# Two Chebyshev layers of a graph network: deeper buffers, normalisation two batches at a time on ScalarE, and fifteen unread products per batch on TensorE

## The chip, the core and the metric

One core of one Trainium2 chip runs the whole kernel. The time is device microseconds of one execution. A core has TensorE (PE, with its weight loads as PEld), VectorE (DVE), ScalarE (ACT), GpSimd (POOL) and SyncE (SP). Each has its own queue of instructions, executed in order; they wait for one another by semaphores.

## What is computed

A graph of 50000 nodes and 50000 edges, sorted by target node, goes through four graph layers, each followed by a layer norm of the sum with its input. The change is in the first of them, a Chebyshev convolution applied twice:

```python
def _cheb_norm(edge_index, edge_weight, n):
    deg = segment_sum(edge_weight, src, num_segments=n)
    dinv = where(deg > 0, rsqrt(maximum(deg, 1e-12)), 0.0)
    return -dinv[src] * edge_weight * dinv[dst]

def _cheb_conv(x, edge_index, w_norm, W0, W1, b):
    tx1 = segment_sum(w_norm[:, None] * x[src], dst, num_segments=x.shape[0])
    return x @ W0 + tx1 @ W1 + b

h = relu(_cheb_conv(x, edge_index, w_norm, W0_1, W1_1, b1))
x = layernorm(x + _cheb_conv(h, edge_index, w_norm, W0_2, W1_2, b2))
```

All rows have 64 float32 features.

## The kernel before

`build` runs set-up stages, then `window_cheb` twice, then `window_filter`, `attention` and `transformer`. The stages follow one another, with the queues emptied between them.

`window_cheb` cuts the 50000 nodes into 500 tiles of S = 100 nodes and takes U = 5 tiles as a batch, so there are WB = 100 batches. The edges into a tile lie in a window of K = 128 edges. For a batch:

- GpSimd gathers the source rows of each tile with one indirect DMA (L1111, in the class `Gather`), from a table of rows already multiplied by `dinv`. There are two buffers `rows`, and a gather for batch b waits for the sums of batch b - 2.
- VectorE writes a one-hot matrix of edges against nodes, times the edge weight, for each tile: `hot` (L1306), two buffers.
- TensorE multiplies rows by one-hots, which gives the transposed sums `pA` (L1257, here called the sums), and transposes the input rows, `pX` (L1247). ScalarE copies both to SBUF, `xT` (L1283) and `aT` (L1289). TensorE then makes the two products `pB` (xT by W0, with the bias as one more row, L1266) and `pC` (aT by W1, L1270).
- VectorE combines them: `z` = pB - pC x dinv (L1314, L1315). In layer 1 it writes two outputs, relu(z) and relu(z) x dinv. In layer 2 it adds `left`, the input of the network (L1325), takes mean and variance by tile (L1142 to L1148, in the class `Norm`), waits for ScalarE's square root (L1163), and normalises the batch before (L1156, L1158).

All operands are float32, and a product of float32 is two instructions on TensorE (a group of five tiles counts ten). The order is made by `stagger`: a list of bodies, each with the number of batches that it runs ahead. On TensorE it is sums of b, transposes of b + 1, products of b. On VectorE it is one-hots of b + 1, combination of b, and in layer 2 the normalisation of b - 1. ScalarE copies the sums of b and the transposes of b + 1, and issues the load of `xin` for b + 3; SyncE issues stores and, in layer 2, the loads of `left`. TensorE, VectorE, ScalarE and SyncE run this as a loop over two batches; GpSimd's is written out.

`keep_busy` (L1343) is used by `window_filter` alone, three times three per batch: a bf16 product of a 128 x 128 by a 128 x 512 tile of ones, into a bank `pF` that nobody reads.

Of the kernel before, what the change touches and what calls it, by code (L numbers as in the profile page):

```python
# [21 lines left out]
U32 = mybir.dt.uint32  # L22
# [8 lines left out]
D = 64  # L31
# [1150 lines left out]

def window_cheb(k, xs, table, w0, w1, bias, outs, skip=None):


    nc, a, sb, sem, ps = k.nc, k.a, k.sb, k.sem, k.ps
    with k.stage() as ctx:
        g = Gather(k, ctx, table)
        norm = Norm(k, ctx)
# [7 lines left out]
        z = sb(ctx, "z", [S, 2, U, D])  # L1197
        y = [sb(ctx, "y", [S, 2, U, D]) for o in outs]
        pX = [ps(ctx, "pX", [D, SU]) for _ in range(2)]
        pA = [ps(ctx, "pA", [D, SU]) for _ in range(2)]  # L1200
        pB = ps(ctx, "pB", [S, U * D])
        pC = ps(ctx, "pC", [S, U * D])
        names = ("s_w", "s_v", "s_xT", "s_xTs", "s_aTs", "s_hot", "s_B", "s_Bused", "s_y", "s_one", "s_v2", "s_leftused")
        s_w, s_v, s_xT, s_xTs, s_aTs, s_hot, s_B, s_Bused, s_y, s_one, s_v2, s_leftused = (sem(ctx, n) for n in names)
        s_in = [sem(ctx, "s_in") for _ in range(2)]
        s_left = [sem(ctx, "s_left") for _ in range(2)]
        s_out = [sem(ctx, "s_out") for _ in range(2)]
        with nc.Block() as block:

            @block.sync  # L1210
            def _(sp):
# [4 lines left out]
                def load(b, h, r):  # L1216
                    if started(r):
                        sp.wait_ge(s_leftused, b - 1)
                    sp.dma_start(left[:, h, :, :], nodes(skip, b)).then_inc(s_left[h], 16)

                def store(b, h, r):
                    sp.wait_ge(s_y, b + 1)
                    for t, o in zip(y, outs):
                        sp.dma_start(nodes(o, b), t[:, h, :, :]).then_inc(s_out[h], 16)
# [7 lines left out]
            @block.gpsimd  # L1232
            def _(pool):
                g.pool(pool)

            @block.tensor
            def _(pe):
                pe.wait_ge(s_w, 48)
                pe.wait_ge(s_one, 1)

                def turn_x(b, h, r):
                    pe.wait_ge(s_in[h], r * 16 + 16)
                    if started(r):
                        pe.wait_ge(s_xTs, b - 1)
                    pe.sem_inc(k.s_pe, 1)
                    for u in range(U):
                        ins = pe.transpose(pX[h][:, u * S:(u + 1) * S], xin[:, h, u, :], k.ident[0:S, 0:S])  # L1247
                    ins.then_inc(s_xT, 1)

                def gathered(b, h, r):  # L1250
                    pe.wait_ge(s_hot, b + 1)
                    if started(r):
                        pe.wait_ge(s_aTs, b - 1)
                    g.landed(pe, h, r)
                    pe.sem_inc(k.s_pe, 1)
                    for u in range(U):
                        ins = pe.matmul(pA[h][:, u * S:(u + 1) * S], g.rows[:, h, u, :], hot[:, h, u, :], start=True, stop=True)  # L1257
                    ins.then_inc(g.s_used, 1)

                def products(b, h, r):  # L1260
                    pe.wait_ge(s_xTs, b + 1)
                    if begun(b):
                        pe.wait_ge(s_Bused, b)
                    pe.sem_inc(k.s_pe, 1)
                    for u in range(U):
                        pe.matmul(pB[:, u * D:(u + 1) * D], xT[:, h, u * S:(u + 1) * S], wx[:, :], start=True, stop=True)  # L1266
                    pe.wait_ge(s_aTs, b + 1)
                    pe.sem_inc(k.s_pe, 1)
                    for u in range(U):
                        ins = pe.matmul(pC[:, u * D:(u + 1) * D], aT[:, h, u * S:(u + 1) * S], wa[:, :], start=True, stop=True)  # L1270
                    ins.then_inc(s_B, 1)
                stagger(pe, WB, (0, gathered), (1, turn_x), (0, products))

            @block.scalar
            def _(act):
                def load(b, h, r):
                    act.dma_start(xin[:, h, :, :], nodes(xs, b)).then_inc(s_in[h], 16)

                def copy_x(b, h, r):
                    act.wait_ge(s_xT, b + 1)  # L1280
                    if started(r):
                        act.wait_ge(s_B, b - 1)
                    act.activation(xT[0:D, h, :], pX[h][:, :], ACT.Copy).then_inc(s_xTs, 1)  # L1283

                def copy_agg(b, h, r):
                    act.wait_ge(g.s_used, b + 1)
                    if started(r):
                        act.wait_ge(s_B, b - 1)
                    act.activation(aT[:, h, :], pA[h][:, :], ACT.Copy).then_inc(s_aTs, 1)  # L1289
# [6 lines left out]
            def _(dve):  # L1296
                dve.memset(xT[D:D + 1, :, :], 1.0).then_inc(s_one, 1)
# [1492 lines left out]
```

## Time and profile before

| | us |
|---|---|
| three runs | 5268.87, 5296.99, 5311.64 |
| median | 5296.99 |
| the profiled execution | 5272.4 |
| its span, first to last instruction | 5267.2 |
| TensorE busy, whole kernel | 4370.4 (83%) |
| VectorE busy | 3648.7 (69%) |
| GpSimd busy | 3147.3 (60%) |
| ScalarE busy | 1513.9 (29%) |
| mean granted clock of TensorE | 0.614 |

The granted clock is a share of 2.4 GHz: 1.00 is 2.4 GHz and 0.50 is 1.2 GHz, the two levels that appear. The shares are means over eight stages with different limits, so the stretches of the two layers have to be read by themselves. In a timeline a row is a start, a duration, an engine, a line and an operation, with the output and the inputs; rows of the same kind are merged, with their number behind an x. The ends of products are modelled, so the distance between two starts says more than a duration. In brackets stands the idle time before the row and what ended it.

### The profile page before, as it was taken

How to read it: one execution, taken by the hardware profiler on the slowest of the kernel's cores; microseconds unless marked ns; L12 is line 12 of the kernel's file. 1: busy time of each engine (PE TensorE's matmuls, PEld its weight loads, DVE VectorE, ACT ScalarE, POOL GpSimd, SP SyncE). 2: the span in 40 equal slices, each digit the busy share in tenths (PEclk: the TensorE clock that was granted, in tenths of full speed). 3: DMA queues.
4: the chain of work that ended last, by engine and by line, in shares of the span. 5: the costliest groups of instructions: out<-in, count | busy, mean ns of one | idle time of the engine just before them, and what ended most of it. 6: DMA issues, size and time to landing. Idle time of an engine off the chain costs nothing. (4 is left out here: it accounts for less than half of the span.)

```text
span 5267.2 us, 73410 instructions
## 1 busy us (share of the span) xinstructions
PE 4370.4 (83%) x20253; PEld 3529.5 (67%) x20253; DVE 3648.7 (69%) x10281; ACT 1513.9 (29%) x3557; POOL 3147.3 (60%) x2805
## 2 busy tenths in 40 slices
PE   7938999989898799996677774988888988888872
PEld 4517888978888677775667764766666666666661
DVE  8854444467777577775677774377777777777786
ACT  0001111111111177774233333223222322232221
POOL 0016777766666577775777773355656555665643
PEclk9965555555555599998555555555555555555555
DMA  4033444433333355554334332211111111111100
GB/s 103 0 112 70 86 87 85 86 74 79 79 79 79 65 111 114 113 115 93 87 92 95 94 94 51 44 29 40 32 37 37 38 34 37 36 37 36 37 20 12
DMA packets 776394, 348.92 MB, mean 66 GB/s; under 512 B 664079, under 2 KB 723179, under 8 KB 773639
## 3 DMA queue, kind: packets, MB, share of 16 engines
q1 hardware_dynamic: 441027, 197.74, 15.5%
q0 software_dynamic: 82112, 84.18, 8.1%
q10 hardware_dynamic: 253000, 64.01, 5.5%
q8 instruction: 109, 1.79, 0.1%
q14 instruction: 146, 1.20, 0.1%
HBM read 255.81 MB, written 89.86 MB: 66 GB/s over the span
## 5 line engine op out<-in xcount | busy, mean ns | idle before, releaser
L1111 POOL DMA_INDIRECT rows<-scaled,w_src x1000 | 958.8, 959 | 408.6 <-issue 302.7
L1697 POOL DMA_INDIRECT rows<-x,w_src x500 | 566.9, 1134 | 191.4 <-issue 150.9
L2114 PE MATMUL pY<-wyv,rowsT 67*128 67x387 f32 x1000 | 665.1, 816 | 0.0
L2053 POOL DMA_INDIRECT rows<-x,w_src x500 | 556.8, 1114 | 142.5 <-issue 140.4
L2060 POOL TENSOR_TENSOR cen<-cen,gamma 100x1280 f32<-100x1280 f32 x75 | 255.4, 3406 | 646.5 <-DVE cen L2367 646.5
L1435 POOL DMA_INDIRECT rows<-x,w_src x500 | 477.3, 955 | 190.2 <-issue 123.0
L2137 PE MATMUL pO<-vw,hot 128*100 128x192 f32 x1000 | 428.2, 530 | 74.7 <-DVE vw L2329 68.8
L1257 PE MATMUL pA<-hot,rows 128*64 128x100 f32 x2000 | 375.8, 373 | 97.3 <-DVE hot L1306 68.5
L2301 DVE TENSOR_TENSOR prod<-pY,xd 128x390 f32<-128x390 f32 x250 | 140.4, 561 | 440.9 <-ACT value L2199 440.9
L2114 PEld LDWEIGHTS pY<-wyv,rowsT 67*128 67x128 f32 x1000 | 316.1, 322 | 152.2 <-issue 138.9
L1289 ACT ACTIVATE aT<-pA 64x500 f32<-64x500 f32 x200 | 116.4, 582 | 1016.3 <-PE pA L1257 1008.6
L2138 PE MATMUL pO<-ws,xT 65*100 65x192 f32 x1000 | 407.3, 509 | 0.0
L1257 PEld LDWEIGHTS pA<-hot,rows 128*64 128x64 f32 x2000 | 319.0, 222 | 126.4 <-issue 119.5
L1270 PE MATMUL pC<-wa,aT 64*100 64x64 f32 x2000 | 373.7, 368 | 0.0
L1266 PE MATMUL pB<-wx,xT 65*100 65x64 f32 x2000 | 357.2, 364 | 0.0
L1266 PEld LDWEIGHTS pB<-wx,xT 65*100 65x100 f32 x2000 | 352.8, 284 | 0.5 <-issue 0.5
L1270 PEld LDWEIGHTS pC<-wa,aT 64*100 64x100 f32 x2000 | 336.8, 271 | 22.7
L1306 DVE TENSOR_SCALAR hot<-iota_s,w_rel,w_weight 128x100 f32<-128x100 f32 x1000 | 273.2, 356 | 97.7 <-DVE y L1158 45.7
L2105 PEld LDWEIGHTS pD<-xg,hotT 100*128 100x128 f32 x1000 | 246.9, 320 | 136.1 <-issue 134.2
L1710 PE MATMUL pE<-er,hotT 100*128 100x1 f32 x1000 | 216.4, 348 | 127.7 <-DVE hotT L1818 127.6
L2137 PEld LDWEIGHTS pO<-vw,hot 128*100 128x100 f32 x1000 | 244.7, 274 | 107.2 <-DVE vw L2329 83.5
L1710 PEld LDWEIGHTS pE<-er,hotT 100*128 100x128 f32 x1000 | 212.1, 324 | 134.0 <-DVE hotT L1818 102.9
(289 smaller groups left out, 8912.0 us busy)
## 6 DMA issues: line engine op xcount, KB each, us to landing
hotT<-rel_rows SPq DMA_DIRECT2D x100, 500.0 KB
stackT<-in_edge_T_dram SPq DMA_DIRECT2D x500, 56.0 KB
rows<-x,w_src POOLq DMA_INDIRECT x1500, 3.4
rows<-scaled,w_src POOLq DMA_INDIRECT x1000, 2.5
xin<-in_x_dram ACTq DMA_DIRECT2D x100, 125.0 KB
hidden<-y SPq DMA_DIRECT2D x100, 125.0 KB
scaled<-y SPq DMA_DIRECT2D x100, 125.0 KB
xin<-hidden ACTq DMA_DIRECT2D x100, 125.0 KB
```

What stands on the lines that cost most here:

```text
L1111: pool.indirect_dma_start(self.rows[:, h, u, 0:D], None, self.table, bass.IndirectOffsetOnAxis(ap=self.k.w_src[:, t:t + 1].bitcast(U32), a ...
L1257: ins = pe.matmul(pA[h][:, u * S:(u + 1) * S], g.rows[:, h, u, :], hot[:, h, u, :], start=True, stop=True)
L1266: pe.matmul(pB[:, u * D:(u + 1) * D], xT[:, h, u * S:(u + 1) * S], wx[:, :], start=True, stop=True)
L1270: ins = pe.matmul(pC[:, u * D:(u + 1) * D], aT[:, h, u * S:(u + 1) * S], wa[:, :], start=True, stop=True)
L1306: ins = dve.tensor_scalar(hot[:, h, u, :], k.iota_s[:, :], k.w_rel[:, t], k.w_weight[:, t], ALU.is_equal, ALU.mult)
L1435: pool.indirect_dma_start(rows[:, b % RB, u, :], None, x, bass.IndirectOffsetOnAxis(ap=k.w_src[:, t:t + 1].bitcast(U32), axis=0)).then_inc ...
L1697: pool.indirect_dma_start(rows[:, b % RB, u, :], None, x, bass.IndirectOffsetOnAxis(ap=k.w_src[:, t:t + 1].bitcast(U32), axis=0)).then_inc ...
L1710: ins = pe.matmul(pE[b % 2][:, u:u + 1], hotT[:, b % 2, u * K:(u + 1) * K], er[:, b % 2, u:u + 1], start=True, stop=True)
L2053: pool.indirect_dma_start(rows[:, q % RQ, u, 0:D], None, x, bass.IndirectOffsetOnAxis(ap=k.w_src[:, t:t + 1].bitcast(U32), axis=0)).then_i ...
L2114: ins = pe.matmul(pY[p % 2][:, i, 0:Y3 + HD], rowsT[:, t // Q % 2, t % Q, :], wyv[:, :], start=True, stop=True)
L2137: pe.matmul(pO[:, i * HD:(i + 1) * HD], hot[:, p // UP % 2, t % UT, :], vw[:, p % 2, i, :], start=True, stop=False)
L2138: ins = pe.matmul(pO[:, i * HD:(i + 1) * HD], xT[:, t // Q % 2, t % Q, :], ws[:, :], start=False, stop=True)
```

## The change

`window_cheb` is written anew. It no longer uses `Gather` and `Norm`, and all loops are written out in full.

- `rows`, `xin` and `left` have four buffers instead of two, `hot` has three, and `z` holds two pairs of batches.
- TensorE's order is: transposes of b + 1, five products of ones, sums of b + 1, five products of ones, products of b, five products of ones. The sums now run a batch ahead of the products.
- SyncE loads `xin` and `left`, four batches ahead, in the order of its stores.
- VectorE makes the one-hots of b + 2 ahead of the combination of b. In layer 2 it computes variance and scales for two batches at once, and a shift, -mean x rstd.
- ScalarE normalises in layer 2, with five activations for a batch (scale and shift as operands), three batches behind the combination.

The diff, cut to what runs:

```diff
 def window_cheb(k, xs, table, w0, w1, bias, outs, skip=None):
+    RB, XB, GB = 4, 4, 2
+    STEPS = WB + GB + 2
...
-        hot = sb(ctx, "hot", [K, 2, U, S])
-        xin = sb(ctx, "xin", [S, 2, U, D])
-        left = sb(ctx, "left", [S, 2, U, D])
+        rows = sb(ctx, "rows", [K, RB, U, D])
+        hot = sb(ctx, "hot", [K, 3, U, S])
+        xin = sb(ctx, "xin", [S, XB, U, D])
+        left = sb(ctx, "left", [S, XB, U, D])
...
             def _(sp):
...
-                if skip is None:
-                    stagger(sp, WB, (0, store))
-                else:
-                    stagger(sp, WB, (2, load), (0, store))
+                for b in range(XB):
+                    load(b)
+                lag = 0 if skip is None else GB + 2
+                for b in range(WB + lag):
+                    if b + XB < WB:
+                        load(b + XB)
+                    if b >= lag:
+                        store(b - lag)
...
             def _(pool):
-                g.pool(pool)
+                for b in range(WB):
+                    if b >= RB:
+                        pool.wait_ge(s_A, b - RB + 1)
+                    for u in range(U):
+                        t = b * U + u
+                        pool.indirect_dma_start(rows[:, b % RB, u, :], None, table,
...
-                stagger(pe, WB, (0, gathered), (1, turn_x), (0, products))
+                turn_x(0)
+                gathered(0)
+                for b in range(WB):
+                    if b + 1 < WB:
+                        turn_x(b + 1)
+                        keep_busy(pe, pF, busy, 5)
+                        gathered(b + 1)
+                    keep_busy(pe, pF, busy, 5)
+                    products(b)
+                    keep_busy(pe, pF, busy, 5)
...
             def _(act):
-                stages = [(0, copy_agg), (1, copy_x), (3, load)]
-                if skip is not None:
-                    stages.append((-1, lambda b, h, r: norm.root(act, h, b + 1)))
-                stagger(act, WB, *stages)
+                def normalise(b):
+                    g, i = b // GB, b % GB
+                    act.wait_ge(s_scale, g + 1)
+                    if b >= 2:
+                        act.wait_ge(s_out[b % 2], 16 * (b // 2))
+                    for u in range(U):
+                        n = i * U + u
+                        ins = act.activation(y[0][:, b % 2, u, :], z[:, g % 2, i, u, :], ACT.Identity, bias=shift[:, g % 2, n:n + 1], scale=rstd[:, g % 2, n:n + 1])
+                    ins.then_inc(s_y, 1)
+                for st in range(-1, STEPS):
+                    if 0 <= st + 1 < WB:
+                        copy_x(st + 1)
+                        copy_agg(st + 1)
+                    if skip is not None:
+                        if st % GB == 0 and GB <= st <= WB:
+                            root(st // GB - 1)
+                        if 0 <= st - GB - 1 < WB:
+                            normalise(st - GB - 1)
...
             def _(dve):
-                    stagger(dve, WB, (1, one_hots), (0, combine), (-1, finish))
+                one_hots(0)
+                one_hots(1)
+                for st in range(STEPS):
+                    if st + 2 < WB:
+                        one_hots(st + 2)
+                    if skip is not None and st % GB == 1 and GB < st <= WB + 1:
+                        scales((st - 1) // GB - 1)
+                    if st < WB:
+                        combine(st)
```

On TensorE, in the middle of a layer, the order was this (`pX` are transposes, `pA` sums, `pB` and `pC` products; the rows without tiles belong to the loop):

```order
L1257 MATMUL pA<-hot,rows 64x100 x5
L1242 ISA
L1247 MATMUL pX<-ident,xin 64x100 x5
L1266 MATMUL pB<-wx,xT 100x64 x5
L1270 MATMUL pC<-wa,aT 100x64 x5
```

and the same place is now:

```order
L1275 MATMUL pX<-ident,xin 64x100 x5
L1186 MATMUL pF<-busy 128x512 x5
L1284 MATMUL pA<-hot,rows 64x100 x5
L1186 MATMUL pF<-busy 128x512 x5
L1292 MATMUL pB<-wx,xT 100x64 x5
L1295 MATMUL pC<-wa,aT 100x64 x5
L1186 MATMUL pF<-busy 128x512 x5
```

Fifteen products of ones have come in, and the sums stand ahead of the products of the batch before.

On VectorE, in the middle of layer 2, a batch was (`hot` one-hots, `z` combination, `y` the normalised batch):

```order
L1306 TENSOR_SCALAR hot<-iota_s,w_rel,w_weight 128x100 x5
L1314 TENSOR_TENSOR z<-pC,w_dinv 100x320
L1315 TENSOR_TENSOR z<-pB,z 100x320
L1325 TENSOR_TENSOR z<-z,left 100x320
L1142 BN_STATS stats<-z 100x6 x5
L1146 BN_AGGR mv<-stats 100x2 x5
L1148 TENSOR_SCALAR var<-mv 100x5
L1156 RECIPROCAL rstd<-rstd 100x5
L1158 TENSOR_SCALAR y<-z,mv,rstd 100x64 x5
```

and in every second batch it is now:

```order
L1392 RECIPROCAL rstd<-rstd 100x10
L1393 SCALAR_TENSOR_TENSOR shift<-mv,rstd 100x10
L1368 TENSOR_TENSOR z<-pC,w_dinv 100x320
L1369 TENSOR_TENSOR z<-pB,z 100x320
L1379 TENSOR_TENSOR z<-z,left 100x320
L1382 BN_STATS stats<-z 100x6 x5
L1385 BN_AGGR mv<-stats 100x2 x5
L1388 TENSOR_SCALAR var<-mv 100x10
L1358 TENSOR_SCALAR hot<-iota_s,w_rel,w_weight 128x100 x5
```

The writes of `y` have left this engine, and the rows of ten columns serve two batches.

## Rows read from the trace of the kernel before

**Rows 1.** Busy time in a stretch: layer 1, then layer 2 (columns as headed).

```profile
core 0: us, PE busy (x) PEld busy (x) DVE busy (x) ACT busy (x) POOL busy (x), PEclk, DMA share, GB/s
426.20:1063.30 637.10, 615.12 (x3495) 567.08 (x3495) 303.57 (x886) 115.70 (x199) 475.93 (x494) 0.52 0.40 85
1078.60:1772.60 694.00, 625.01 (x3495) 574.30 (x3495) 546.07 (x2464) 128.10 (x298) 471.33 (x494) 0.51 0.36 77
```

**Rows 2.** Groups of instructions: GpSimd in layer 1, then in layer 2.

```profile
L1111 POOL DMA_INDIRECT rows<-scaled,w_src x494 | 476.0, 964 | 152.8 <-issue 152.8
...
L1111 POOL DMA_INDIRECT rows<-scaled,w_src x495 | 472.3, 954 | 212.5 <-issue 123.1 <-PE pA L1257 89.3
```

**Rows 3.** Timeline of TensorE in layer 1: first, middle and last batches.

```profile
426.24 1.90 PE L1257 MATMUL pA<-hot,rows 128*64 128x100 f32 x10 [3.17 <-issue]
...
574.48 1.90 PE L1257 MATMUL pA<-hot,rows 128*64 128x100 f32 x10 [0.74 <-DMA rows<-scaled,w_src]
...
580.74 1.93 PE L1257 MATMUL pA<-hot,rows 128*64 128x100 f32 x10
...
1057.64 1.93 PE L1257 MATMUL pA<-hot,rows 128*64 128x100 f32 x10
...
1061.35 1.93 PE L1270 MATMUL pC<-wa,aT 64*100 64x64 f32 x10
```

**Rows 4.** Timeline of layer 2: TensorE's first sums, VectorE's middle batch, TensorE's last batch.

```profile
1078.62 1.90 PE L1257 MATMUL pA<-hot,rows 128*64 128x100 f32 x10 [3.25 <-issue]
...
1404.74 0.49 DVE L1314 TENSOR_TENSOR z<-pC,w_dinv 100x320 f32<-100x320 f32 x1
...
1408.84 1.27 DVE L1158 TENSOR_SCALAR y<-z,mv,rstd 100x64 f32<-100x64 f32 x5
...
1411.66 0.49 DVE L1314 TENSOR_TENSOR z<-pC,w_dinv 100x320 f32<-100x320 f32 x1
...
1766.97 1.90 PE L1257 MATMUL pA<-hot,rows 128*64 128x100 f32 x10 [0.28 <-DVE hot L1306]
...
1770.66 1.93 PE L1270 MATMUL pC<-wa,aT 64*100 64x64 f32 x10
```

**Rows 5.** Waits in layer 2: who waited for whom, us in total, times, longest.

```profile
PE pA L1257 <- DVE hot L1306: 68.5, 97, 2.0
```

**Rows 6.** Timeline of TensorE in layer 1, a batch at the high clock.

```profile
694.42 1.04 PE L1257 MATMUL pA<-hot,rows 128*64 128x100 f32 x10 [0.35 <-DMA rows<-scaled,w_src]
695.40 0.62 PE L1247 MATMUL pX<-ident,xin 100*64 100x100 f32 x5
695.85 1.02 PE L1266 MATMUL pB<-wx,xT 65*100 65x64 f32 x10
696.80 1.09 PE L1270 MATMUL pC<-wa,aT 64*100 64x64 f32 x10
```

**Rows 7.** Timeline of TensorE in the filter stage, products of ones cold, then warm.

```profile
1828.60 1.49 PE L1346 MATMUL pF<-busy 128*128 128x512 bf16 x3
1829.88 2.23 PE L1471 MATMUL pH<-w,soft 65*128 65x64 f32 x10
...
1846.37 0.81 PE L1346 MATMUL pF<-busy 128*128 128x512 bf16 x3
1847.02 1.23 PE L1471 MATMUL pH<-w,soft 65*128 65x64 f32 x10
```

**Rows 8.** Busy time in a stretch of the filter stage, before and after the clock rises.

```profile
1805.10:1839.20 34.10, 34.10 (x121) 22.81 (x120) 10.21 (x32) 10.60 (x16) 17.87 (x19) 0.50 0.32 71
1839.20:2440.00 600.80, 600.80 (x4096) 426.48 (x4096) 427.83 (x1714) 422.19 (x942) 443.48 (x465) 1.00 0.51 111
```

**Rows 9.** Timeline: the last statistics and normalisation of layer 2; five normalisations on ScalarE, filter stage.

```profile
1775.89 0.17 DVE L1148 TENSOR_SCALAR var<-mv 100x5 f32<-100x5 f32 x1
...
1778.16 1.21 DVE L1158 TENSOR_SCALAR y<-z,mv,rstd 100x64 f32<-100x64 f32 x5
...
2105.13 1.75 ACT L1527 ACTIVATE y<-z,shift,rstd 100x64 f32<-100x64 f32 x5
```

More of the change, by code:

```diff
@@ L1180, in newton_steps, with keep_busy @@
         pool.sem_inc(self.s_std, 1)
+def keep_busy(pe, bank, ones, n):
+    for _ in range(n):
+        pe.matmul(bank[:, :], ones[:, 512:512 + K], ones[:, 0:512], start=True, stop=True)
 def window_cheb(k, xs, table, w0, w1, bias, outs, skip=None):
     nc, a, sb, sem, ps = k.nc, k.a, k.sb, k.sem, k.ps
+    RB, XB, GB = 4, 4, 2
+    GT = GB * U
+    NG = WB // GB
+    STEPS = WB + GB + 2
     with k.stage() as ctx:
-        g = Gather(k, ctx, table)
-        norm = Norm(k, ctx)
-        hot = sb(ctx, "hot", [K, 2, U, S])
-        xin = sb(ctx, "xin", [S, 2, U, D])
-        left = sb(ctx, "left", [S, 2, U, D])
+        rows = sb(ctx, "rows", [K, RB, U, D])
+        hot = sb(ctx, "hot", [K, 3, U, S])
+        xin = sb(ctx, "xin", [S, XB, U, D])
+        left = sb(ctx, "left", [S, XB, U, D])
         xT = sb(ctx, "xT", [D + 1, 2, SU])
@@ L1313, in combine @@
                     dve.wait_ge(s_B, b + 1)
[L1314 to L1315 removed]
+                    if skip is not None and g >= 2:
+                        dve.wait_ge(s_y, (g - 1) * GB)
+                    link(dve.tensor_tensor(r, view(pC), dinv, ALU.mult))
+                    link(dve.tensor_tensor(r, view(pB), r, ALU.subtract))
                     dve.sem_inc(s_Bused, 1)
@@ L1322, in combine @@
+                        link(dve.scalar_tensor_tensor(y[1][:, b % 2, :, :], r, 0.0, dinv, ALU.max, ALU.mult))
                         dve.sem_inc(s_y, 1)
-                    else:
-                        dve.wait_ge(s_left[h], r * 16 + 16)
-                        c.link(dve.tensor_tensor(z[:, h, :, :], z[:, h, :, :], left[:, h, :, :], ALU.add))
-                        dve.sem_inc(s_leftused, 1)
-                        norm.first(dve, c.link, z[:, h, :, :], h)
-                    c.end()
@@ L1343, in keep_busy @@
-def keep_busy(pe, bank, ones, n):
-    for _ in range(n):
-        pe.matmul(bank[:, :], ones[:, 512:512 + K], ones[:, 0:512], start=True, stop=True)
+                        return
+                    dve.wait_ge(s_left[b % XB], 16 * (b // XB + 1))
+                    link(dve.tensor_tensor(r, r, left[:, b % XB, :, :], ALU.add))
+                    dve.sem_inc(s_leftused, 1)
+                    for u in range(U):
+                        ins = dve.bn_stats(stats[:, b % 2, u, :], r[:, u, :])
@@ new lines, in combine, with scales @@
+                    link(ins)
+                    for u in range(U):
+                        ins = dve.bn_aggr(mv[:, g % 2, i * U + u, :], stats[:, b % 2, u, :])
+                    link(ins)
+                    if i == GB - 1:
+                        dve.tensor_scalar(var[:, g % 2, :], mv[:, g % 2, :, 1], EPS, None, ALU.add).then_inc(s_var, 1)
+                def scales(g):
+                    dve.wait_ge(s_std, g + 1)
+                    link(dve.reciprocal(rstd[:, g % 2, :], rstd[:, g % 2, :]))
+                    dve.scalar_tensor_tensor(shift[:, g % 2, :], mv[:, g % 2, :, 0], -1.0, rstd[:, g % 2, :], ALU.mult, ALU.mult).then_inc(s_scale, 1)
```

135 lines of the change are left out of this document (66 added, 69 removed).

## The prediction

> **What bounds the kernel now.** I read the page's first two sections, then the busy time of each stretch, then the waits, then the timeline of single batches. The change touches only the two Chebyshev layers, which take 637 and 694 us on TensorE [rows 1] of a span of 5267 us. In both of them TensorE looks full, 615 of 637 us and 625 of 694, but at a granted clock of 0.52 and 0.51, which is the lower of its two levels, 1.2 GHz. The reader is to see that a busy engine at half its clock is not yet a bound, and to ask who else has a pace.
>
> Layer 1 has two paces side by side. GpSimd issues five gathers for a batch; one costs (476.0 + 152.8) / 494 = 1.273 us with its issue gap, five 6.37 us, and no gap of GpSimd in that stretch is put down to another engine [rows 2]. TensorE at 1.2 GHz needs 6.26 us for a batch without a wait (580.74 - 574.48). The layer's own pace is (1057.64 - 426.24) / 99 = 6.38 us [rows 3]: it is the gathers'. So more buffers and less waiting have nothing to win in layer 1.
>
> Layer 2 goes at (1766.97 - 1078.62) / 99 = 6.95 us a batch [rows 4]. Its gathers cost 0.954 us and, in the 404 gaps that are plain issue, 123.1 / 404 = 0.305 us: five are 6.29 us. GpSimd also waits 89.3 us for TensorE's sums, as it has two buffers only [rows 2]. TensorE waits 68.5 us for one-hots in 97 batches [rows 5]. The one-hots come late since VectorE is full in its own order: from one first z to the next, 1404.74 to 1411.66, it has 6.92 us of combination, statistics, normalisation (1.27 us) and one-hots [rows 4]. That is layer 2's bound, and the excess over the gathers' pace, 99 x (6.95 - 6.29) = 65 us, is all that buffers can win in this kernel.
>
> **The change, part by part.** *Buffers.* Rows, xin and left get four, one-hots three. In layer 1 that is worth nothing: the pace of the gathers hides it [rows 2, 3]. In layer 2 they remove the 89.3 us wait of GpSimd.
>
> *Normalisation to ScalarE, for two batches at once.* VectorE loses 1.27 us and half of its reciprocal and variance work per batch; its 6.92 us become about 5.6. ScalarE gains 1.75 us (the same five activations in the next stage, [rows 9]) on top of its two copies. Both end below 6.29 us. ScalarE's wait for the scales stands ahead of its next two copies, but those are wanted only a batch later: the sums run a batch ahead, so the copies have more than 6 us of cover, and nothing is charged. If the cover were gone, a late copy would cost TensorE what it is late, at most those 1.75 us a batch. The xin loads leave ScalarE's queue for SyncE's, where they stand behind the wait for a store; four buffers mean that they are issued four batches ahead, and they cost nothing.
>
> *The end of layer 2.* Now one normalisation follows another: from the last variance (1775.89 + 0.17) to the end of the last y (1778.16 + 1.21) are 3.3 us [rows 9], with two normalisations of 1.21 and 0.9 for roots and reciprocals. After the change the root of the last pair stands ahead of three batches' normalisation: half of the 0.9, and 3 x 1.75, are 5.7 us, **+2.4**.
>
> *The fifteen products of ones.* The kernel's next stage has the same instruction, nine times a batch. There the granted clock stood at 0.50 for the first 34 us of uninterrupted work and then at 1.00 for 601 us [rows 8]. In its rows three of them hold TensorE for 1829.88 - 1828.60 = 1.28 us at the low clock, 0.427 each, and for 1847.02 - 1846.37 = 0.65 us at the high one, 0.217 each [rows 7]. Fifteen cost 6.40 us cold and 3.25 us warm. They are queued in order, with nothing that lets TensorE skip them.
>
> *The real work of TensorE warm.* A few batches of layer 1 ran at the high clock. Sums took 695.40 - 694.42 = 0.98 us, transposes 0.45, the first products 0.95, and the second, of the same number of columns, I take at 0.95 [rows 6]: 3.33 us. The other bound is half of the cold 6.26, 3.13. I take 3.30, close to the rows that are really warm. So TensorE's batch is 3.30 + 3.25 = **6.55 us warm** (6.38 to 6.58), and 6.26 + 6.40 = 12.66 us cold.
>
> That is the heart of the matter: 6.55 is above both gather paces, 6.37 and 6.29. The fillers buy the high clock, halve the real work, and spend all that they bought. TensorE becomes the bound of both layers.
>
> A rule of the Trainium skill speaks against this ("TensorE: Matmul & The Clock Gate", "Back-to-back issue gap"): a sustained stream of weight load and matmul pairs is said to run at about 131 ns per matmul for 512 columns, less than the isolated gap of about 216 ns. By it fifteen fillers would take 2.0 us and TensorE 5.3 us, well under the gathers. The rows, which are of just such a stream, have 0.217 us, so here the trace disagrees with the page and the sum goes by the trace.
>
> *The cold start.* Each layer begins after a stretch without work for TensorE; the filter stage does so too and starts at 0.50 [rows 8], and means of 0.52 and 0.51 leave no room for warm starts here either [rows 1]. I take the filter stage's 34.1 us until the clock rises (bounds: no cold start at all, and one twice as long). In it TensorE makes 34.1 / 12.66 = 2.7 batches where 5.2 were due: 34.1 x (1 - 6.55 / 12.66) = 16.5 us lost per layer (0 to 33), and an engine that is itself the bound never wins them back.
>
> *Sum.* From the first sum to the end of the last products: the first two batches are apart by the gathers' 6.3 us, then 98 x 6.55 = 641.9, then the last batch's sums, products and the three groups of fillers that stand around them (1.0 + 1.1 + 1.9 + 1.1 + 1.1 + 1.9 = 8.1), and 16.5 cold: 672.8 us. Layer 1 has 1061.35 + 1.93 - 426.24 = 637.0 now: **+35.8**. Layer 2 has 1770.66 + 1.93 - 1078.62 = 694.0 [rows 3, 4]: **-21.2**. With the end of layer 2, +2.4, the change costs 17 us. The profiled execution took 5272.4 us (span 5267.2), which gives 5289; it lies 25 us below the median of the three runs, 5297, from which the same sum gives 5314. I predict between them, 5300 us: no difference that can be measured. Layer 1 slower, layer 2 faster.
>
> **Rivals.** *A, the gathers stay the bound.* If a warm batch of TensorE takes less than about 6.3 us (a filler under 0.2 us, or real work under 3.1), layer 1 keeps its 637 and layer 2 falls by 65. The cold starts cost 17 us each at first, of which a TensorE with slack wins a part back, say 10 left. Sum: -65 + 20 + 2 = -43, so 5229 on the profiled time, 5254 on the median; 5209 with no cold cost at all. For it: the halved 3.13, which gives 6.38, nearly there. Against it: the warm rows, and the transitions between fillers and float32 groups are already within them. By the figure of the Trainium skill above ("TensorE: Matmul & The Clock Gate", "Back-to-back issue gap") the time would come out here.
>
> *B, slower: the clock doesn't hold.* In both layers the engine is now over 90% busy and the clock yet stays low for most of the time, so being busy is not enough [rows 1]. If after its rise the clock is low for a fifth of the time, a batch takes 6.55 / (1 - 0.2 x 0.483) = 7.25 us, 200 batches +140, and the kernel 5430. It decides at 5 to 6% of low clock, which adds 0.18 us a batch and with the 17 us makes 1%. For it: float32 groups of up to 1.9 us stand between the fillers, longer than in the filter stage. Against it: the filter stage held 1.00 for 601 us with nine fillers a batch, and here there are fifteen, which is half of TensorE's warm time, with no gap in its work [rows 8].
>
> *C, the clock never rises.* 12.66 us a batch, +1220 us, some 6500. Nothing in the rows of the filter stage speaks for it.
>
> **Numbers.** The forecast 0.57 (its own range 5270 to 5335, from 6.45 to 6.58 us and 0 to 33 us cold per layer, and the two starting points), A 0.20, B 0.16, C 0.04, other 0.03. A change under 1%, 53 us, is what a measurement of this kernel can hardly tell from none. A lies across that line: half of it counts as faster, with a small part of the forecast's low end (0.14); B, C and the forecast's upper end are slower (0.24); 0.62 within 1%. The range that leaves out 2 in 10 reaches into A and half-way into B: 5235 to 5400.
>
> **What would show it.** TensorE's clock near 1.00 in both layers after 30 to 40 us of 0.50; first sums of neighbouring batches 6.5 to 6.6 us apart in both layers; fillers at 0.217 us; GpSimd now waiting for TensorE's sums in both layers, also in layer 1; VectorE with a gap ahead of every combination in layer 2; TensorE 673 us long in each. I am wrong if the pace is 6.3 to 6.4 with a GpSimd that waits for nothing (A), if stretches of 0.50 recur inside the layers (B), or if TensorE waits for a copy of ScalarE or for one-hots, which would be an order that I read wrongly.

## The result

Over 20 runs of each, the kernel before has a median of 5264.4 us and the changed one 5294.3 us. The ratio is 1.0063, with a 95% interval of 1.0033 to 1.0094: 17 to 49 us slower, and within 1%. (Executions in a slower state of the chip, one of these 40, are left out of ratios.) The forecast was +17 us and a median of 5300; the medians are 30 us apart.

The profiled execution of the changed kernel took 5282.66 us. Its page begins with the span, and its row of the granted clock shows where the change is:

```profile
span 5279.4 us, 73589 instructions
...
PEclk9968999999999889999555555665555555555555
```

Busy time in a stretch, layer 1 and layer 2, from the first sums to the end of the last products (columns as headed; before: [rows 1]):

```profile
core 0: us, PE busy (x) PEld busy (x) DVE busy (x) ACT busy (x) POOL busy (x), PEclk, DMA share, GB/s
427.80:1104.40 676.60, 675.67 (x4986) 462.09 (x4987) 296.18 (x881) 115.67 (x199) 474.42 (x494) 1.00 0.37 81
1121.20:1796.70 675.50, 675.44 (x4986) 461.99 (x4987) 409.35 (x1920) 290.26 (x730) 472.41 (x493) 1.00 0.36 80
```

Layer 1 went from 637 to 677 us and layer 2 from 694 to 676. The clock is 1.00, and TensorE is busy for all of both stretches.

Timeline of TensorE in the middle of layer 1, one batch:

```profile
900.07 1.07 PE L1284 MATMUL pA<-hot,rows 128*64 128x100 f32 x10
901.08 1.25 PE L1186 MATMUL pF<-busy 128*128 128x512 bf16 x5
902.17 1.02 PE L1292 MATMUL pB<-wx,xT 65*100 65x64 f32 x10
903.11 1.09 PE L1295 MATMUL pC<-wa,aT 64*100 64x64 f32 x10
904.14 1.25 PE L1186 MATMUL pF<-busy 128*128 128x512 bf16 x5
905.23 0.59 PE L1275 MATMUL pX<-ident,xin 100*64 100x100 f32 x5
905.66 1.25 PE L1186 MATMUL pF<-busy 128*128 128x512 bf16 x5
906.83 1.07 PE L1284 MATMUL pA<-hot,rows 128*64 128x100 f32 x10
```

From sums to sums are 906.83 - 900.07 = 6.76 us. The first warm sums of a layer and the last are 98 batches apart, and the mean over them is 6.760 us in both layers: nothing else makes itself felt.

GpSimd in layer 1, then in layer 2 (groups of instructions; before: [rows 2]):

```profile
L1262 POOL DMA_INDIRECT rows<-scaled,w_src x490 | 471.1, 961 | 172.8 <-issue 132.1 <-PE pA L1284 40.8
...
L1262 POOL DMA_INDIRECT rows<-scaled,w_src x496 | 475.4, 959 | 176.4 <-issue 133.6 <-PE pA L1284 42.8
```

In layer 1 GpSimd never waited for TensorE before. Now it does, 41 us.

To see where the profiled executions differ, I add up to one place, the filter stage's first products, which start at 1798.86 before and at 1825.25 after, +26.4 us. Layer 1's first sums start 1.6 later, layer 1 is 39.6 longer, the gap between the layers 1.5, layer 2 is 18.5 shorter, and the stretch up to the filter stage 2.3 longer. The span has grown by 12.2 only; the other -14 us fall in stages that the change does not touch, and of that size is the scatter between executions.

### The profile page after: what moved, and what is told of

It is laid out like the page before. It is cut to its first block and busy times, and to the rows that moved or that the text cites. A ratio compares the mean times of both kernels' runs of the same rounds, so it can differ in the third digit from the quotient of the medians.

```text
span 5279.4 us, 73589 instructions
## 1 busy us (share of the span) xinstructions
PE 4449.2 (84%) x23243; PEld 3284.6 (62%) x23243; DVE 3501.6 (66%) x9733; ACT 1679.0 (32%) x4007; POOL 3145.5 (60%) x2805
## 5 line engine op out<-in xcount | busy, mean ns | idle before, releaser
L1186 PE MATMUL pF<-busy 128*128 128x512 bf16 x3890 | 1001.8, 383 | 0.0
L2171 PE MATMUL pY<-wyv,rowsT 67*128 67x387 f32 x1000 | 645.3, 795 | 0.0
L1186 PEld LDWEIGHTS pF<-busy 128*128 128x128 bf16 x3890 | 350.2, 102 | 290.2 <-issue 5.5
L1368 DVE TENSOR_TENSOR z<-pC,w_dinv 100x320 f32<-100x320 f32 x200 | 98.3, 492 | 578.6 <-PE pC L1295 451.9
L1314 ACT ACTIVATE xT<-pX 64x500 f32<-64x500 f32 x200 | 116.2, 581 | 658.3 <-PE pX L1275 658.3
L2284 ACT ACTIVATE sq<-cen 100x1280 f32<-100x1280 f32 x100 | 127.0, 1270 | 518.1 <-DVE cen L2407 518.1
L2195 PEld LDWEIGHTS pO<-ws,xT 65*100 65x100 f32 x1000 | 273.1, 273 | 26.1
L2162 PE MATMUL pD<-xg,hotT 100*128 100x65 f32 x1000 | 229.1, 378 | 67.4 <-ACT xd L2250 67.2
L362 PE MATMUL deg<-oht,ohp 125*125 125x400 f32 x800 | 271.9, 503 | 16.5 <-DVE oht L339 16.5
```

The source lines that it names most:

```text
L362: ins = pe.matmul(deg[:, :], ohp[:, h, u, :], oht[:, h, u, :], start=isinstance(b, int) and b == 0 and u == 0, stop=False, skip_group_chec ...
L1186: pe.matmul(bank[:, :], ones[:, 512:512 + K], ones[:, 0:512], start=True, stop=True)
L2162: ins = pe.matmul(pD[:, i * W:(i + 1) * W], hotT[:, p // UP % 2, t % UT * K:(t % UT + 1) * K], xg[:, p // GP % XG, t % GT, :], start=True, ...
L2171: ins = pe.matmul(pY[p % 2][:, i, 0:Y3 + HD], rowsT[:, t // Q % 2, t % Q, :], wyv[:, :], start=True, stop=True)
L2195: ins = pe.matmul(pO[:, i * HD:(i + 1) * HD], xT[:, t // Q % 2, t % Q, :], ws[:, :], start=False, stop=True)
```

## The experiments

Each kernel was timed against the kernel before on the same chip. "Layer" is from the first sums to the end of the last products in the profiled execution, one for each kernel.

| | ratio, 95% | layer 1, us | layer 2, us |
|---|---|---|---|
| before | 1 | 637.0 | 694.0 |
| changed: fifteen | 1.0063 (1.0033 to 1.0094) | 676.6 | 675.5 |
| e1: twelve | 0.9899 (0.9855 to 0.9942) | 630.4 | 634.4 |
| e3: nine | 0.9900 (0.9858 to 0.9942) | 639.2 | 639.4 |
| e8: six | 0.9880 (0.9831 to 0.9930) | 641.3 | 632.4 |
| e2: none | 1.0000 (0.9968 to 1.0031) | 658.0 | 657.1 |
| e4: fifteen in one place | 1.0092 (1.0057 to 1.0127) | 684.1 | 684.0 |
| e5: twelve, two row buffers | 0.9868 (0.9818 to 0.9918) | 629.1 | 633.1 |
| e6: twelve, VectorE normalises | 0.9882 (0.9833 to 0.9931) | 629.6 | 629.2 |
| e7: before, with fifteen | 1.0125 (1.0086 to 1.0164) | 676.5 | 693.6 |
| e9: before, VectorE written out | 0.9931 (0.9898 to 0.9963) | 631.8 | 664.1 |
| e10: before, all written out | 0.9909 (0.9874 to 0.9945) | 633.0 | 666.0 |
| e11: e10, with nine | 0.9877 (0.9841 to 0.9912) | 632.2 | 642.9 |

**e1, e3, e8 and e2: how many products of ones.** Only their number changes:

```diff
-                        keep_busy(pe, pF, busy, 5)
+                        keep_busy(pe, pF, busy, 4)
                         gathered(b + 1)
-                    keep_busy(pe, pF, busy, 5)
+                    keep_busy(pe, pF, busy, 4)
                     products(b)
-                    keep_busy(pe, pF, busy, 5)
+                    keep_busy(pe, pF, busy, 4)
```

with 4 in e1, 3 in e3, 2 in e8 and 0 in e2.

> The changed kernel with twelve products of ones per batch, four in each of the three places. Theory: TensorE is the bound of both layers in the changed kernel, at 6.76 us a batch, of which the fillers are 15 x 0.217. Three fewer give 6.76 - 0.65 = 6.11 us, under the gathers' 6.29, so the pace of both layers is 6.3 us, each layer is about 632 us long, and the kernel is some 90 us faster than the changed one and 55 to 60 us faster than the one before: ratio about 0.989. Rival: the pace is set by the order of ScalarE and VectorE in the changed kernel (the wait for a store ahead of each normalisation); then the pace stays near 6.7 us in layer 2 and the ratio is above 0.998.

Measured: 0.9899, and the layers 630 and 634 us long. Groups of instructions of e1, GpSimd in layer 1, then in layer 2:

```profile
L1262 POOL DMA_INDIRECT rows<-scaled,w_src x477 | 455.2, 954 | 145.5 <-issue 145.5
...
L1262 POOL DMA_INDIRECT rows<-scaled,w_src x458 | 441.9, 965 | 139.7 <-issue 139.7
```

No wait for TensorE is left; all of GpSimd's gaps are its own. (0.954 + 0.305) x 5 = 6.30 us is the pace of the layer. Three fillers of 0.217 us each, taken away 200 times, would be 130 us if TensorE had gone on to bind; 87 us of it came, the rest is what lies under the gathers' pace. So the theory holds: in the changed kernel the fillers themselves are the bound. The rival, a pace set by ScalarE's waits for stores, falls.

> The changed kernel with nine products of ones per batch, three in each place. If the clock holds, TensorE needs 6.76 - 1.30 = 5.46 us, the gathers bind at 6.3 us and the time is that of the kernel with twelve (ratio 0.989). If the idle fifth of a microsecond per place lets the clock fall, a batch at 1.2 GHz takes 6.26 + 9 x 0.427 = 10.1 us and each tenth of the batches that is cold costs 200 x 0.1 x 3.8 = 76 us: slower than with fifteen from two tenths on.

> The changed kernel with six products of ones per batch, two in each place. Nine held the clock at 1.00. If six do, TensorE needs 6.76 - 1.95 = 4.8 us warm and the gathers bind, ratio 0.99. If they don't, a batch at 1.2 GHz takes 6.53 + 6 x 0.427 = 9.1 us, and the layers lie between 640 and 910 us by the share that is cold: ratio over 1.01 from an eighth of the time cold.

Measured: 0.9900 with nine and 0.9880 with six, in place of the losses that a falling clock would have brought. Busy time in layers 1 and 2 of e8:

```profile
428.70:1070.00 641.30, 483.25 (x4025) 380.99 (x4093) 297.47 (x881) 115.47 (x199) 482.70 (x494) 0.98 0.40 85
1086.90:1719.30 632.40, 485.23 (x4025) 381.76 (x4093) 408.18 (x1919) 283.53 (x728) 473.08 (x493) 0.98 0.39 85
```

TensorE works 483 us of 641 and has a clock of 0.98, its first cold microseconds included. Between twelve and six products of ones the intervals can't tell the times apart. Layer 1 is some 9 us longer in e3 and 11 in e8 than in e1, since its gathers are: 0.975 and 0.979 us each, against 0.954. The trace shows that this mean hides two kinds. In every kernel the median gather takes 0.95 us, and the means differ by how many take over 1 us: in layer 1 of e1 4 of 500, of e8 85, and 84 of those 85 overlap VectorE's write of the second output. How a gather is lengthened is plainer in layer 2, see e11.

> The changed kernel with no products of ones, all else kept. Theory: the gathers' 6.29 us a batch bind; TensorE at 1.2 GHz needs 6.26 us without waits and hardly disturbs them, so both layers run at 6.3 to 6.4 us a batch at a clock of about 0.5, and the ratio to the kernel before is 0.987 to 0.992: all the gain of the rewriting is in buffers and in the normalisation moved to ScalarE. Rival, the high clock is what the rewriting lives on: without it each batch shows TensorE's latency, the pace is above 6.6 us, and this kernel is over 1% slower than the one with twelve.

Measured: 1.0000. Neither expectation met it: it is no gain, and it is 1% above e1. Busy time of e2 in layers 1 and 2, and a batch of TensorE in its timeline:

```profile
427.50:1085.60 658.10, 653.82 (x3495) 577.57 (x3495) 295.89 (x882) 115.73 (x199) 492.46 (x494) 0.50 0.39 83
1102.20:1759.30 657.10, 653.78 (x3495) 577.54 (x3495) 409.94 (x1919) 288.12 (x733) 475.28 (x493) 0.50 0.38 82
```

```profile
801.78 1.93 PE L1292 MATMUL pB<-wx,xT 65*100 65x64 f32 x10
...
803.64 1.93 PE L1295 MATMUL pC<-wa,aT 64*100 64x64 f32 x10
...
805.50 1.04 PE L1275 MATMUL pX<-ident,xin 100*64 100x100 f32 x5
...
806.47 1.93 PE L1284 MATMUL pA<-hot,rows 128*64 128x100 f32 x10
...
808.33 1.93 PE L1292 MATMUL pB<-wx,xT 65*100 65x64 f32 x10
```

TensorE is the bound again, at 1.2 GHz: from first products to first products 808.33 - 801.78 = 6.55 us. I had taken the 6.26 us of the old order. They began behind a wait; the next batch of the kernel before, whose groups all follow without one, takes 6.30 us (580.74 to 587.04). In the new order the transposes hold TensorE for 0.97 us instead of 0.84 (806.47 - 805.50) and the first products for 1.86 instead of 1.74 (803.64 - 801.78); the sums and the second products take 1.86 in both. That is the whole difference of 0.25 us. In the kernel before, the first weight load of the first products begins 0.17 us ahead of the product, under the transposes; in e2 no group's does. That the groups of the new code wait for their semaphores at the first instruction may be the reason, and was not tested. So the high clock is worth 1% in this kernel (e1 against e2), because the new order at 1.2 GHz lies above the gathers' 6.3 us.

**e4: fifteen in one place.**

```diff
-                        keep_busy(pe, pF, busy, 5)
+                        keep_busy(pe, pF, busy, 15)
                         gathered(b + 1)
-                    keep_busy(pe, pF, busy, 5)
+                    keep_busy(pe, pF, busy, 0)
                     products(b)
-                    keep_busy(pe, pF, busy, 5)
+                    keep_busy(pe, pF, busy, 0)
```

> The changed kernel with all fifteen products of ones in one place, between the transposes and the sums of the next batch. Theory: the 0.21 us by which a batch (6.76) exceeds the 6.55 of the forecast are spent where float32 groups and fillers meet; with one place instead of three some 0.1 to 0.15 of it go, 6.61 to 6.66 us a batch, 20 to 30 us less than the changed kernel. Rival: they are in the groups themselves, then 6.76 stays. If the long float32 stretch lets the clock fall, stretches of 0.50 appear inside the layers and the time rises by over 1%.

Measured: 1.0092, layers of 684 us, a batch of 809.25 - 802.41 = 6.84 us. The expectation was a gain of 20 to 30 us, and it was wrong: TensorE's timeline in e4 is

```profile
802.41 1.07 PE L1284 MATMUL pA<-hot,rows 128*64 128x100 f32 x10
803.42 1.09 PE L1292 MATMUL pB<-wx,xT 65*100 65x64 f32 x10
804.44 1.09 PE L1295 MATMUL pC<-wa,aT 64*100 64x64 f32 x10
805.47 0.62 PE L1275 MATMUL pX<-ident,xin 100*64 100x100 f32 x5
805.92 3.40 PE L1186 MATMUL pF<-busy 128*128 128x512 bf16 x15
809.25 1.07 PE L1284 MATMUL pA<-hot,rows 128*64 128x100 f32 x10
```

Fifteen fillers take 3.33 us together, 0.222 each, about what they take in three places (1.09 + 1.09 + 1.17 = 3.35). The float32 groups have become longer, 3.51 us together instead of 3.41: the first products take 1.02 us here, where they took 0.94 behind fillers. In the changed kernel their first weight load begins 0.22 us ahead of the product, under the fillers (901.95, 902.17); here it begins with it. Ahead of the sums the fillers cover no load in either kernel. So the 0.2 us were not lost where fillers and groups meet: with one such place instead of three the batch got longer.

**e7: the fillers alone.** The kernel before, with a filler body in TensorE's order:

```diff
-                stagger(pe, WB, (0, gathered), (1, turn_x), (0, products))
+                def fill(b, h, r):
+                    keep_busy(pe, pF, busy, 5)
+                stagger(pe, WB, (0, gathered), (0, fill), (1, turn_x), (0, fill), (0, products), (0, fill))
```

> The kernel before with fifteen products of ones per batch and nothing else of the change: five behind the sums, five behind the transposes, five behind the products. Theory: they raise the clock and at the same time make TensorE the bound: layer 1 at about 6.7 us a batch, 670 us or more, as in the changed kernel. Layer 2 can't be faster than VectorE's 6.9 us and shows part of the fillers on top, 690 to 730 us. Ratio 1.007 to 1.015. Rival, the fillers are the good part of the change: ratio under 0.995.

Measured: 1.0125. Busy time in layers 1 and 2 of e7:

```profile
426.00:1102.50 676.50, 660.40 (x4891) 462.42 (x4992) 308.82 (x886) 115.57 (x199) 469.95 (x494) 1.00 0.37 80
1117.80:1811.40 693.60, 664.65 (x4891) 462.72 (x4992) 543.70 (x2464) 131.66 (x298) 474.99 (x494) 1.00 0.36 77
```

Layer 1 is 676.5 us, the changed kernel's 676.6: all of layer 1's loss is the fillers'. Layer 2 stays at 693.6, to be set against 694.0, at twice the clock: there TensorE did not bind before, and fifteen fillers fit beside what did.

**e5 and e6: what gave layer 2 its gain.** Both start from e1. e5 takes two of the four row buffers away:

```diff
-    RB, XB, GB = 4, 4, 2
+    RB, XB, GB = 2, 4, 2
```

> The kernel with twelve products of ones (e1), with two buffers for the gathered rows instead of four. The prediction said that in layer 2 the buffers remove GpSimd's wait of 89 us. If that wait was only VectorE's lateness passed on, it is gone without them: a gather lands 2.6 us after its issue and the sums take 1 us, together under the 6.3 us that the next five gathers take. Then layers of 630 to 636 us, as with four, and ratio 0.99. If depth itself pays, GpSimd waits for sums again and the layers are 640 us or more.

Measured: 0.9868, layers of 629 and 633 us. GpSimd waits for TensorE in neither. The second pair of row buffers is worth nothing here; the 89 us of waits before were another engine's lateness passed on. The third buffer of `hot`, which the new order needs, was not tried by itself.

e6 gives the normalisation back to VectorE:

```diff
-                        if 0 <= st - GB - 1 < WB:
-                            normalise(st - GB - 1)
...
-                lag = 0 if skip is None else GB + 2
+                lag = 0 if skip is None else GB + 1
...
+                        ins = dve.tensor_scalar(y[0][:, b % 2, u, :], z[:, g % 2, i, u, :], mv[:, g % 2, n, 0:1], rstd[:, g % 2, n:n + 1], ALU.subtract, ALU.mult)
...
+                    if skip is not None and 0 <= st - GB - 1 < WB:
+                        normalise(st - GB - 1)
                     if st < WB:
                         combine(st)
```

> The kernel with twelve products of ones (e1), with the normalisation of layer 2 back on VectorE (five scalings of 0.24 us, 1.2 us a batch), and its stores issued a batch earlier. Layer 1 is not touched: 630 us. If VectorE's load is what held layer 2 in the kernel before, it has about 4.2 + 1.2 us of busy time a batch and 0.5 to 1 us of gaps between dependent operations: 6.3 to 6.5 us if the new order is all that was needed, up to 6.9 us if the load is what binds. Layer 2 between 634 and 690 us; ratio 0.990 to 0.999.

Measured: 0.9882, and layer 2 is 629.2 us, the shortest of all the layers 2. Busy time in layers 1 and 2 of e6:

```profile
428.20:1057.90 629.70, 606.47 (x4602) 433.78 (x4689) 296.54 (x882) 115.68 (x199) 470.20 (x494) 0.99 0.41 86
1075.00:1704.30 629.30, 605.05 (x4603) 432.77 (x4689) 528.95 (x2400) 120.66 (x248) 469.95 (x493) 1.00 0.40 86
```

VectorE is busy for 529 of 629 us of layer 2, 5.3 us a batch, and before it was busy for 546 of 694 [rows 1]. It has nearly the same work and no longer binds: it now waits some 0.45 us a batch for TensorE's products. So neither the row buffers nor the engine of the normalisation was it.

**e9, e10 and e11: the loops.** e9 is the kernel before, with VectorE's order written out in place of a loop over two batches:

```diff
+def written_out(eng, nb, *stages):
+    leads = [lead for lead, _ in stages]
+    for s in range(-max(leads), nb - min(leads)):
+        for lead, body in stages:
+            if 0 <= s + lead < nb:
+                body(s + lead, (s + lead) % 2, (s + lead) // 2)
...
-                    stagger(dve, WB, (1, one_hots), (0, combine), (-1, finish))
+                    written_out(dve, WB, (1, one_hots), (0, combine), (-1, finish))
```

e10 does it on all four engines that had loops, and e11 adds three products of ones behind the sums, the transposes and the products.

> The kernel before with one change: VectorE's order in the two layers is written out in full instead of a loop over two batches. No fillers, two buffers, normalisation on VectorE, the order of every engine as before. e5 and e6 showed that neither the buffers nor the move to ScalarE gave layer 2 its gain. Theory: in a loop each wait is against a computed value, and that puts 0.15 to 0.35 us between dependent operations of VectorE, 1.4 us of its 6.92 us a batch; written out, these gaps go, VectorE needs about 5.7 us, and layer 2 falls from 694 to 632 to 645 us (the gathers' 6.3 us, with TensorE still at 1.2 GHz and 6.26 us). Ratio 0.988 to 0.992. Rival: the gain came from the order, one-hots two batches ahead and scales for two batches at once; then layer 2 stays above 680 us and the ratio above 0.997.

> The kernel before with all loops of the two layers written out, nothing else: no fillers, no new order. If VectorE's gaps were all, the same as e9. If TensorE, ScalarE and SyncE also lose time to computed waits, a little less: layer 1 630 to 637, layer 2 630 to 640, ratio 0.987 to 0.991. TensorE stays at 1.2 GHz most of the time; its 6.26 us a batch in this order (against 6.53 in the new one, e2) are just under the gathers' 6.29, so both layers may stay some microseconds above the gathers' pace.

> e10 with nine products of ones per batch, three behind the sums, the transposes and the products. If TensorE's 6.26 us at 1.2 GHz still cost something in e10, this brings both layers to 6.3 us a batch, 629 to 634 us, ratio 0.986 to 0.989; if not, it is the same as e10, and the fillers are worth nothing in either order but what they cost where there are too many.

Measured: 0.9931, 0.9909 and 0.9877. Layer 2 falls by 30 us with VectorE's loop alone; the other engines' loops add nothing; nine fillers take another 23 (in the whole kernel's ratio the intervals of e10 and e11 overlap). Timeline of VectorE in layer 2, first in the kernel before, then in e9:

```profile
1403.53 1.52 DVE L1306 TENSOR_SCALAR hot<-iota_s,w_rel,w_weight 128x100 f32<-128x100 f32 x5 [0.64 <-DVE y L1158]
...
1405.99 0.49 DVE L1325 TENSOR_TENSOR z<-z,left 100x320 f32<-100x320 f32 x1 [0.24 <-DVE z L1315]
1406.72 0.73 DVE L1142 BATCH_NORM_STATS2 stats<-z 100x6 f32<-100x64 f32 x5 [0.24 <-DVE z L1325]
...
1410.43 1.30 DVE L1306 TENSOR_SCALAR hot<-iota_s,w_rel,w_weight 128x100 f32<-128x100 f32 x5 [0.32 <-DVE y L1158]
```

```profile
1404.20 1.36 DVE L1315 TENSOR_SCALAR hot<-iota_s,w_rel,w_weight 128x100 f32<-128x100 f32 x5 [0.15 <-DVE y L1167]
...
1406.05 0.49 DVE L1324 TENSOR_TENSOR z<-pB,z 100x320 f32<-100x320 f32 x1
1406.68 0.49 DVE L1334 TENSOR_TENSOR z<-z,left 100x320 f32<-100x320 f32 x1
1407.41 0.73 DVE L1151 BATCH_NORM_STATS2 stats<-z 100x6 f32<-100x64 f32 x5 [0.24 <-DVE z L1334]
```

The gap ahead of the one-hots is 0.32 and 0.64 us in turn in the loop, which is one of two batches, and always 0.15 us written out. That alone is 0.33 us a batch on average, and the layer's pace falls by 0.30, from 6.95 to 6.65. The other gaps hardly change: ahead of the last z 0.15 and 0.24 in turn become 0.15, ahead of the reciprocal 0.22 and 0.30 become 0.22, and the 0.24 ahead of the statistics stays. (A gap under 0.15 us gets no bracket: from 1406.05 + 0.49 to 1406.68 are 0.14.) The expectation of 632 to 645 us was too good, since 1.1 of the 1.4 us of gaps a batch stay, and VectorE's order still binds in e9 and e10: in the middle 560 us of e9's layer 2 it waits for TensorE for 3.3 us in all. What in the loop costs the time, its turn or its computed waits, the runs do not tell apart.

Of e11, busy time in both layers, and then, in layer 2, GpSimd's group, a wait, and a piece of the timeline:

```profile
427.20:1059.30 632.10, 580.02 (x4393) 422.78 (x4394) 300.14 (x886) 115.48 (x199) 475.80 (x494) 0.95 0.41 87
1074.60:1717.50 642.90, 568.42 (x4393) 414.71 (x4394) 535.40 (x2463) 134.62 (x298) 485.39 (x494) 0.97 0.40 85
```

```profile
L1120 POOL DMA_INDIRECT rows<-scaled,w_src x443 | 436.0, 984 | 135.0 <-issue 135.0
```

```profile
PE pA L1268 <- DVE hot L1321: 66.8, 77, 0.9
```

```profile
1403.64 0.95 POOL L1120 DMA_INDIRECT rows<-scaled,w_src  x1 [0.30 <-issue]
...
1404.66 0.49 DVE L1340 TENSOR_TENSOR z<-z,left 100x320 f32<-100x320 f32 x1
...
1404.89 1.08 POOL L1120 DMA_INDIRECT rows<-scaled,w_src  x1 [0.30 <-issue]
```

Layer 2 has a pace of 6.43 us, and (0.984 + 0.305) x 5 = 6.44, so the gathers seem to bind. But VectorE has no time over either: it waits for no other engine, and TensorE waits for its one-hots in 77 of some 88 batches. And the gathers are long where they meet one operation of VectorE. In layer 2 of e11 95 of 500 take over 1 us, and 94 of these were issued while VectorE's addition of `left` (z<-z,left) ran, as the one at 1404.89. In layer 2 of all 13 kernels that holds for 305 of the 403 gathers over 1 us, and every one of the 305 ended 0.82 to 0.83 us after the end of that addition: the gather stands until the addition is over. So my reading of e11 is that VectorE's order binds, and that one gather of five runs into the addition and keeps GpSimd in step with it. No run tests this. From e11 to e6, with its new order and twelve fillers, layer 2 loses another 14 us.

## Why the prediction was right, point by point

**The bound before.** Layer 1 by the gathers: shown. Every kernel whose TensorE needs no more than 6.3 us a batch has a layer 1 of 629 to 641 us, as the kernel before has 637. Layer 2 by VectorE's order: shown in place, misread in kind. I wrote that VectorE is "full in its own order" and put the blame on its load, so that the move to ScalarE should cure it. e6 shows that the load did not bind. What did were about 1.4 us a batch of gaps between dependent operations (115 us in 80 batches in the middle of the layer), in an order that left TensorE to wait for one-hots. Writing the loop out takes 30 us of it (e9), nine fillers in the old order 23 more (e11 against e10), and from there to the new order with twelve are 14 (e6). How the fillers shorten a batch in which VectorE waits for nobody stays open.

**"In layer 2 they remove the 89.3 us wait of GpSimd."** Removed, yes, but not by the buffers (e5).

**The move to ScalarE at no cost.** Right, and it bought nothing: e6 does without. VectorE's batch, forecast at 5.6 us, comes to 4.6 in e1 (6.36 less 1.73 of waits). Waits in layer 2 of the changed kernel (us in total, times, longest):

```profile
DVE z L1368 <- ACT y L1333: 126.7, 46, 3.4
ACT y L1333 <- DMA x<-y: 108.7, 92, 2.7
```

ScalarE stands 109 us waiting for stores, VectorE 127 us for ScalarE, and both lie in time that TensorE's pace leaves over. I had not foreseen either wait, only charged them rightly at nothing.

**TensorE's batch, 6.55 us.** This is the term that was mis-sized: 6.76 was measured, 0.18 above even its upper bound of 6.58. Fillers: 3.35 us instead of 3.25, since the five ahead of the sums hold TensorE for 1.17 us (906.83 - 905.66). Float32 work: 1.01 for the sums, 0.94 and 1.03 for the products, 0.43 for the transposes, 3.41 instead of 3.30. The largest part of that, 0.08 us, is the second products, which I took to be as long as the first; at 1.2 GHz the kernel before has 1.86 us for them against 1.74 (583.44, 585.18, 587.04), so its trace could have told me. Over 98 batches the term made +20 us. The conclusion that hung on it, fifteen fillers put TensorE above both gather paces, held with more room, and rival A fell: e1 shows what A would have looked like. The figure of the Trainium skill, about 131 ns for a product of 512 columns in a sustained stream ("TensorE: Matmul & The Clock Gate", "Back-to-back issue gap"), did not show in any run here: 0.217 us in the changed kernel, 0.222 us in fifteen without a break (e4).

**The cold start, 34 us and 16.5 us lost per layer.** Wrong, far too long. Timeline of TensorE at the start of layer 1:

```profile
427.80 1.90 PE L1284 MATMUL pA<-hot,rows 128*64 128x100 f32 x10 [2.89 <-DMA rows<-scaled,w_src]
...
430.47 2.27 PE L1186 MATMUL pF<-busy 128*128 128x512 bf16 x5
433.66 1.04 PE L1284 MATMUL pA<-hot,rows 128*64 128x100 f32 x10 [0.93 <-DMA rows<-scaled,w_src]
```

The first sums took 1.90 us, the next, 5.9 us later, 1.04: the clock had risen in between, and in layer 2 after 4.8 us as well. In the kernels with six to fifteen fillers it rose 4 to 10 us after the first sums. In the filter stage it rose 41 us after the first products of the stage's batches in the kernel before (from 1798.86), 65 us after them in the changed one (from 1825.25), 29 in e4 and 125 in e7. The stage next door was the nearest row, and it was no guide. The means of 0.52 and 0.51 told nothing of the start either: in the kernel before the clock was low nearly all through the layers. This error, -16 us in each layer, and the one of the batch, +20 us, nearly cancel: 672.8 us was forecast for a layer, 676.6 and 675.5 were measured. That the sum was near is partly luck.

**The median, 5300.** It lay between 5289, reckoned from the profiled execution, and 5314, from the median of three runs, 5297. Over 20 runs the median of the kernel before is 5264, 33 us lower. The forecast +17 on it gives 5281, and the changed kernel has 5294. So 5300 is near by luck as well; that the difference would be under 1% is what held.

**The end of layer 2.** +2.4 us was forecast, 2.3 us was measured on the way to the filter stage. The last variance and the three normalisations behind it:

```profile
1799.74 0.17 DVE L1388 TENSOR_SCALAR var<-mv 100x10 f32<-100x10 f32 x1
...
1800.07 3.41 ACT L1333 ACTIVATE y<-z,shift,rstd 100x64 f32<-100x64 f32 x10
...
1804.05 1.76 ACT L1333 ACTIVATE y<-z,shift,rstd 100x64 f32<-100x64 f32 x5 [0.58 <-DMA x<-y]
```

From 1799.91 to 1805.81 are 5.9 us, forecast 5.7; a wait of 0.58 us for a store is in it. The gap between the layers, which I took as unchanged, grew by 1.5 us.

**Rival B, the clock doesn't hold.** It did: 0.95 or more, cold start included, in both layers of every kernel with six fillers or more (0.98 in e8, 0.95 and 0.97 in e11). Inside the layers of e8 and e11 it fell to 0.50 again and again for a short time, which is what B described, but there TensorE had time over; in the changed kernel it did not fall between the first rise and the end of a layer. My point that being busy is not enough for a high clock stands: e2 was busy at 654 of 658 us, at 0.50.

## What to carry to other kernels

Fillers that raise TensorE's clock are worth only the slack that they leave: add the warm time of the real work and of the fillers, and compare the sum with the pace of the engine that binds. Here six were as good as twelve, and fifteen turned a gain of 1% into a loss of 0.6%. Whether they are needed at all is a question of its own: with the old order, two buffers and no filler, e10 has 0.9909 by its loops alone. When an engine looks full in its own order, separate its busy time from the gaps between its dependent operations before moving work away; here the same work on the same engine fitted once the loop was written out and the order changed. And a change of several parts can end near zero though one part is good and another bad: e1 and e7 lie 2% apart, and the changed kernel between them.

The versions with six to twelve fillers, e11 and the two variants of e1 all beat both kernels, by about 1% against the kernel before; among themselves, and against e10, the intervals do not order them. What binds then, but for layer 2 of e10 and, as I read it, of e11, is GpSimd's issue of five gathers per batch.

## What the runs showed of the hardware that I had not expected

- TensorE at 654 of 658 us busy with float32 work stayed at a clock of 0.50 for two whole layers (e2), while at 483 of 641 us busy with six bf16 products per batch among it, it was at 0.98 (e8).
- After idle time the clock rose within 4 to 10 us in the layers with fillers, and in the filter stage, which has fillers too, 29 to 125 us after the first products of its batches. The runs do not say what makes the difference.
- In a loop over two batches VectorE began its one-hots 0.32 and 0.64 us in turn behind the operation before; written out, 0.15 us. Between dependent operations inside the batch the loop cost 0.09 us in every second batch or nothing.
- The first products, ten float32 instructions, took TensorE 1.74 us at 1.2 GHz where their first weight load began under the group before (the kernel before), and 1.86 us where it did not (e2); at 2.4 GHz 0.94 us behind fillers and 1.02 without (e4).
- A gather of 128 rows held GpSimd for 0.95 us, or, when it was issued while VectorE added `left` to z, until 0.82 to 0.83 us after that addition's end if that was later (all 305 such gathers over 1 us). The means of a layer run from 0.951 us (layer 1 of e7) to 0.997 (layer 1 of e2), up to 23 us over 500 gathers. In e2, where TensorE binds, the long gathers cost nothing; so a mean price of a gather that equals the pace does not show that the gathers set it.
